# Turning the attention's scaled keys with transposing DMAs instead of TensorE transposes

### What does this kernel compute?

```python
q, k, v = heads(xn @ Wq), heads(xn @ Wk), heads(xn @ Wv)
alpha = jax.nn.sigmoid(heads(xn @ Wa + ba))
k = k / jnp.maximum(knorm, NORM_EPS)
def step(S, inp):
    q_t, k_t, v_t, a_t = inp
    S = a_t[..., None] * S + k_t[..., None] * v_t[..., None, :]
    o_t = jnp.einsum('bhji,bhj->bhi', S, q_t)
    return (S, o_t)
```

### What was edited?

The transposes on TensorE, their two PSUM tiles and the copies on ScalarE are gone. SP issues one transposing DMA for each pair of heads, from `kr` to `ktm`. It issues those of pairs 0 and 1 ahead of the loads of `xf_t`, and those of pairs 2 and 3 between the loads 7 and 8. TensorE waits for all four ahead of the first chunk step, and ScalarE's `cinv` of pair p waits for the DMA of pair p - 2. The numbering of the projection pieces, which alternate between two PSUM banks, closes up where the turned keys had a number.

```diff
-SQ_AFTER, TK_AFTER, QD_AFTER, QK_AFTER = 3, 8, 3, 4
+SQ_AFTER, QD_AFTER, QK_AFTER = 3, 3, 4
...
-    for _p in range(NIC):
-        if _k == K_AT[_p] + TK_AFTER:
-            G_INDEX["tk", _p] = len(G_INDEX)
...
+                def turn_keys(p):
+                    sp.wait_ge(ve_kr, NIC * h + p + 1)
+                    sp.wait_ge(ve_qd, NIC * h + p + 1)
+                    sp.dma_start(out=ktm[p][:, :].rearrange("q (n c) -> q n c", c=128), in_=kr[p % 2][:, :],
+                                 transpose=True).then_inc(kt_ld[p], 16)
+
+                turn_keys(0)
+                turn_keys(1)
                 for j in range(N_XF):
+                    if j == 8:
+                        turn_keys(2)
+                        turn_keys(3)
                     load_xf(j)
...
-                        if k == K_AT[p] + TK_AFTER:
-                            pe.wait_ge(ve_kr, NIC * h + p + 1)
-                            bank = pTk[bank_g(h, G_INDEX["tk", p])]
-                            for n in range(NCH):
-                                op = pe.transpose(bank[:, n * 128:(n + 1) * 128],
-                                                  kr[p % 2][:, n * CHUNK:(n + 1) * CHUNK], ident_b[:, :])
-                            op.then_inc(pe_pj, 1)
...
                         if n == 0:
                             pe.wait_ge(ac_pj, N_G * (h + 1))
                             pe.wait_ge(ve_pm, 2 * NIC * (h + 1))
+                            for p in range(NIC):
+                                pe.wait_ge(kt_ld[p], 16 * (h + 1))
...
-                        if k == K_AT[p] + TK_AFTER + 1:
-                            piece("tk", p)
-                            ac.wait_ge(ve_qd, NIC * h + p + 1)
-                            ac.copy(ktm[p][:, :], pTk[G_INDEX["tk", p] % 2][:, :]).then_inc(ac_pj, 1)
...
-                                ac.wait_ge(pe_pj, N_G * h + G_INDEX["tk", p - 2] + 1)
+                                ac.wait_ge(kt_ld[p - 2], 16 * (h + 1))
```

More of the change, by code:

```diff
@@ L403, in build_program @@
         ve_qd = sem("ve_qd")
+        kt_ld = sems("kt_ld", NIC)
         pe_qk = sem("pe_qk")
@@ L573, in build_program @@
         with ExitStack() as c:
[L575 to L581, removed]
             pX = [ps(f"pX{i}", [128, 512], F32, c) for i in range(2)]
@@ L1114, in slots @@
                     for p in range(NIC):
-                        if k == K_AT[p] + TK_AFTER:
-                            pe.wait_ge(ve_kr, NIC * h + p + 1)
-                            bank = pTk[bank_g(h, G_INDEX["tk", p])]
-                            for n in range(NCH):
-                                op = pe.transpose(bank[:, n * 128:(n + 1) * 128],
-                                                  kr[p % 2][:, n * CHUNK:(n + 1) * CHUNK], ident_b[:, :])
-                            op.then_inc(pe_pj, 1)
-                    for p in range(NIC):
                         half = k - Q_AT[p] - QK_AFTER
```

### What does the profiler show before the change?

How to read it: one execution, slowest core, us unless ns; L and a number is a source line. 1 busy time by engine, 2 the same in 40 slices (tenths; PEclk the granted TensorE clock), 3 DMA queues, 4 the chain that set the end, 5 groups by cost and what they waited for, 6 DMA issues and landing times.

```text
span 2337.3 us, 44760 instructions; the slowest of 8 cores (2327.9 to 2337.3 us)
## 1 busy us (share of the span) xinstructions
PE 2274.1 (97%) x14398; PEld 1351.3 (58%) x14480; DVE 1405.1 (60%) x2324; ACT 889.6 (38%) x1723; POOL 412.1 (18%) x755
## 2 busy tenths in 40 slices
PE   7999999999999999999999999999999999999999
PEld 3444446666666666665444444566666666666654
DVE  5367875555667555557554788755565765555553
ACT  5787423333333333333437863233333323333310
POOL 2021321111111111110011214111111111111110
PEclk9999999999999999999999999999999999999999
DMA  7368676767675767677973568465656665756585
GB/s 155 59 89 132 111 125 79 95 89 94 89 96 80 95 89 93 86 96 142 200 124 62 95 123 150 87 99 83 100 83 99 88 91 78 104 80 103 75 155 133
DMA packets 121900, 239.95 MB, mean 103 GB/s; under 512 B 13520, under 2 KB 13648, under 8 KB 121168
## 3 DMA queue, kind: packets, MB, share of 16 engines
q0 software_dynamic: 100800, 195.08, 59.3%
q1 hardware_dynamic: 20880, 42.03, 7.4%
HBM read 415.32 MB, written 16.78 MB: 185 GB/s over the span
## 4 chain that ended last, share of the span: by engine, by line
PE 89%; DVE 4%; issue 3%; DMA 3%; ACT 1%; DVEq 0%; ACTq 0%; POOL 0%; SPq 0%; POOLq 0%
PE pZ L1265 28%; PE pX L1265 18%; PE pY L1265 16%; PE pu L1035 9%; PE pu L994 5%; PE pX L1273 4%; PE pG L1087 3%; PE pZ L1273 2%; PE pG L1096 1%; DMA w2b<-w2t 1%; DMA xin<-x 1%; PE pY L1273 1%; PE pH L1189 1%; DMA ring<-w3t 0%; PE pG L1189 0%
## 5 line engine op out<-in xcount | busy, mean ns | idle before, releaser
L1265 PE MATMUL pY<-e,aslot 128*128 128x342 bf16 x1536 | 253.9, 308 | 4.7 <-DVE e L1711 2.7
L842 POOL DMA_DIRECT2D aslot<-h2t x256 | 135.1, 528 | 621.1 <-PE pX L1265 270.1
L1265 PE MATMUL pZ<-r1q,aslot 128*128 128x342 bf16 x1536 | 239.0, 307 | 4.7 <-DVE pZ L1838 2.3
L1265 PE MATMUL pZ<-e,aslot 128*128 128x342 bf16 x1536 | 243.4, 308 | 0.0
L842 POOL DMA_DIRECT2D aslot<-h1t x256 | 135.7, 530 | 610.5 <-PE pX L1265 333.4
L1265 PE MATMUL pZ<-r0q,aslot 128*128 128x342 bf16 x1536 | 239.1, 307 | 1.9 <-DVE aslot L1755 1.1
L1265 PEld LDWEIGHTS pY<-e,aslot 128*128 128x128 bf16 x1536 | 147.8, 98 | 82.2 <-issue 11.0
L1265 PEld LDWEIGHTS pZ<-r1q,aslot 128*128 128x128 bf16 x1536 | 147.2, 97 | 82.8 <-issue 9.7
L1265 PEld LDWEIGHTS pZ<-r0q,aslot 128*128 128x128 bf16 x1536 | 147.8, 97 | 78.0 <-issue 3.7
L1265 PEld LDWEIGHTS pZ<-e,aslot 128*128 128x128 bf16 x1536 | 148.8, 98 | 74.4 <-issue 1.2
L1265 PE MATMUL pX<-r0q,aslot 128*128 128x342 bf16 x1024 | 169.6, 308 | 1.9 <-ACT s L2345 1.9
(11 more groups left out here) (231 smaller groups left out, 3684.5 us busy)
## 6 DMA issues: line engine op xcount, KB each, us to landing
aslot<-h1t POOLq DMA_DIRECT2D x256, 256.0 KB, 6.4
aslot<-h2t POOLq DMA_DIRECT2D x256, 256.0 KB, 6.3
w1b<-w1t POOLq DMA_DIRECT2D x64, 256.0 KB, 5.7
w2b<-w2t POOLq DMA_DIRECT2D x64, 256.0 KB, 6.6
ring<-w3t POOLq DMA_DIRECT2D x32, 512.0 KB, 10.0
xin<-x SPq DMA_DIRECT2D x16, 512.0 KB, 10.0
xf_t<-xf SPq DMA_DIRECT2D x32, 256.0 KB, 8.2
res<-xf_t SPq DMA_DIRECT2D x32, 256.0 KB, 6.4
```

Of the source, the lines that this page charges most:

```text
L842: gp.dma_start(out=aslot[s_][:, :], in_=layer_w[st][c + N_PAIR * (int(name[1]) - 1), :, k0:k0 + NQ, :].rearrange("p c o -> p (c o)")).then ...
L1265: op = pe.matmul(bank[:, 0:THIRD], w[:, kc * 128:(kc + 1) * 128], b[:, kc, :], start=((name == "16" or name == "8" and g in FIRST) and kc ...
```

### What were the times without the change?

| what | before |
|---|---|
| time, median of three runs | 2339.73 us (2336.99 to 2521.75) |
| the profiled execution's own time | 2339.16 us |
| its span on the slowest core | 2337.3 us |
| TensorE busy | 2274.1 us, 97% of the span |
| ScalarE, VectorE, GpSimd busy | 38%, 60%, 18% |
| share of TensorE in the chain that ended last | 89% |
| slots' stretch 180 to 222 us: TensorE busy | 37.41 of 42.00 us |
| the same stretch: DMA share | 0.88 |
| the four `xf_t` loads 4 to 7 of half 0 | issued from 201.48 us on, over 1.75 us |
| first products with the turned keys | 222.5 us |

### What did the forecast say?

TensorE, busy for 97% of the span, was taken to bound the kernel. Terms: -4.3 us transposes, +6 us waits, +2 us late weights, about +4 us, 2343 us; range 2334 us (no wait) to 2370 us (waits of some 17 us a half).

### Did it help?

The edit cost 1.2% of the run time.

The kernel with the change took 2366.65 us (median of six executions), the kernel before 2338.68 us. The ratio is 1.0117, 95% interval 1.0081 to 1.0153: slower by about 1%. The profiled execution took 2363.45 us, its span is 2361.6 us. Ratios leave out slow executions: one of the six here (2722.68 us, one die at a granted clock of 0.85) and one of the six before (2521.75 us).

The account below looks back on a forecast made before the run.

Parts of the forecast that it names:

- The place: Last pair's transposing DMA ahead of the first product with turned keys: tight, 9.0 us available; pairs 0 and 1 cost nothing.
- The gain: TensorE's queue: eight groups of eight transposes removed, 0.54 us each, 4.3 us won in all.
- The traffic: DMA engines shared with weights `w1b` and `w2b`, on which VectorE's sums and then TensorE hang: 1 us a half of delay.
- The landing: Last transposing DMA of each half: lands in 10 to 14 us, so TensorE waits about 3 us a half, 6 in all.
- The other side: Transposing DMAs of small pieces take 30 us or more, delaying tight pairs and weights: about 2400 us; slower by over 2%: 0.12.

### Why was the prediction right on the size class and too low on the waits?

The main cause of the measured 1.17% is TensorE's wait, once in each half, for the last transposing DMA, because that DMA is issued in the same microsecond as the 1 MB load of the output projection's weights. With that load moved 16 us later and nothing else changed, the waits were gone on all cores and the kernel took 2339.83 us, 0.9999 of the kernel before. The transposing form has its part: with the load at its old place and plain copies of the same bytes, which leave the turning out, the kernel took 2344.03 us (1.0018).

The forecast was 2343 us, within a range of 2334 to 2370 us and within 2% of the kernel before. The measured 2366.65 us lie in both, 24 us above the forecast and near the range's top. That it stayed inside is partly luck: the top allowed for waits of 17 us a half, the slowest core of the profiled execution waited 10 us a half, and the rest came from costs that the sum did not have.

- *The place.* The prediction named the last pair as the tight one, with 9.0 us between its readiness and the first product. Right: with pairs 2 and 3 back on TensorE and pairs 0 and 1 by DMA the kernel took 2337.03 us (0.9986), so the first two pairs cost nothing.
- *The gain.* 4.3 us were put on eight groups of transposes. With four groups gone and no DMA wait, the ratio of 0.9986 (0.9973 to 0.9999) is 3.3 us (0.2 to 6.3 us); half of 4.3 us lies inside. But with all eight gone and no wait, the output projection's load moved, nothing was gained: 0.9999, and at the best end of its interval, 0.9983, 4.0 us. The traffic and a lower clock ahead of the first chunk step (both below) can have taken it; the share of each is not shown.
- *The landing, the term that was mis-sized.* "10 to 14 us for the last one, so TensorE waits about 3 us in each half": in half 0 of the profiled execution it landed in 11.1 to 21.0 us, median 19.1, and TensorE waited 2.1 to 12.1 us there. The estimate started from plain transfers of the same size among the usual weights' loads and overlooked two things. First, the 1 MB `wo` load falls on exactly this moment, as it did in the kernel before (213.06 us); without it the same DMA landed in 5.3 to 8.5 us. Second, the form counts: with plain copies of the same bytes, `wo` still beside them, the last one landed in 6.1 to 14.2 us, median 11.6.
- *One core for eight.* The sum took a typical wait, but the time is the slowest core's. Summed over both halves the waits were 6.3 to 24.6 us, mean 14.8; the two cores at 2361.5 us had 24.6 and 20.5 us.
- *The clock, not in the sum.* After the idling the granted clock is 0.50 for some 3.5 us, which made the first chunk slots of the profiled core 1.5 and 1.8 us longer. With filler products that covered the wait, a core kept 1.00 and the slot its 3.51 us.
- *The clock ahead of the wait, not in the sum either.* On some cores the granted clock fell to 0.50 for some 3 us between 195 and 220 us, which cost the profiled core 1.6 us. That happened on 4 of 8 cores of the change, on 2 with the output projection's load moved, on 3 with plain copies and on 2 with filler products. It happened on none of the kernel before and on none of the three kernels in which TensorE still turned pairs 2 and 3. So it goes with TensorE's last transposes gone, and on those cores it takes back part of their gain. What tips it is not shown: on the profiled core TensorE was busy for 1.42 of the 2.50 us ahead of the fall, against 1.46 us in the kernel before, where the clock stayed at 1.00.
- *The traffic.* 1 us a half was put on later weights. With the two tight DMAs issued but not waited for until eight slots later, the ratio was 1.0026 against 0.9986 without them, some 9 us; issued twice, 1.0048. So it is probably more than the estimate, but with wide intervals, and the traces do not show the way well: over eight cores TensorE waited 8.2 us for `w1b` and `w2b` without these DMAs, 8.8 us with them and 15.8 us with them twice. With the output projection's load moved, all four pairs by DMA ran at 0.9999 and two pairs by DMA at 0.9986, intervals overlapping, so there the traffic's cost is not told from noise.
- *The account on the profiled core.* Waits of 20.5 us and clock of 3.3 us less 4.3 us of transposes are 19.5 us; its waits for `w1b` (none before, 2.5 us after) and for the weight sums (7.9 against 7.3 us) make 22.6 us. With the 1.6 us of lower clock ahead of the wait that is 24.2 of the 24.3 us that its span grew.
- *The other side.* A landing of 30 us or more, to 2400 us, did not come in the profiled execution, though the DMAs do move small pieces (1,056 packets of about 250 bytes each). The longest landing of the last pair was 23.1 us, of the pair before it 27.1 us, both in half 1 of core 1, and the longest wait 13.5 us.

The Trainium skill's "Advanced Engine Details and Errata", section "X-Bar Transpose (TRN2)", says that transposing DMAs are as fast as regular ones. That did not hold here, and the measurement decides. Ahead of the same weights' loads the first one of half 0 landed in 4.7 to 8.1 us and a plain copy of the same bytes in 2.4 or 2.5 us. Beside the busy second queue the last one took 19.1 against 11.6 us in the median.

### What carries over to other kernels?

A DMA that replaces engine work turns a cost that is the same each time into one that is drawn on every core, and the slowest core pays the longest draw. Before moving work there, list what is issued within a microsecond of the last such DMA before its reader: one large load that isn't needed yet is worth more than the transposes (here some 27 us against 4 us). Give the tight transfers a quiet moment; the ones with slack cost nothing. And work taken off TensorE is no sure gain: with the load moved, the kernel without the key transposes on TensorE was no faster than with all of them.

### What did the runs show of the hardware that was not expected?

- Of the same 256 KB, a transposing DMA landed in 3.1 us at best, in 4.7 to 8.1 us just ahead of the weights' loads (a plain copy in 2.4 or 2.5 us), in 5.3 to 8.5 us beside 512 KB of weights, and in 11.1 to 21.0 us with a further 1 MB on the other queue (the last three for half 0 of eight cores each).
- A transposing DMA is 1,056 packets of about 250 bytes here, a plain one of the same size 144.
- After 10.5 us of dense products and 4.8 us of idling the granted clock was 0.50 when TensorE resumed.
- With the transposes off TensorE, the granted clock fell to 0.50 for some 3 us on 4 of 8 cores in half 0 with no long wait ahead of it; on core 6 TensorE had been busy for 1.42 of the last 2.50 us.
